# A Mamba, FFN and attention layer on eight cores: chunk 0's weights cast at once into idle buffers, post weights converted DRAM to DRAM, one channel per partition with 16 states in the free dimension

**Profile.** One profiled execution on the slowest core, in us unless ns is written; L12 is line 12 of the kernel. 1 busy time (PEld: TensorE's weight loads), 2 busy tenths in 40 slices (PEclk: granted clock), 3 DMA queues, 4 the chain that ended last, 5 costly groups with the idle time before them and its releaser, 6 DMA issues.

```text
span 3122.2 us, 53791 instructions; the slowest of 8 cores (3085.3 to 3122.2 us)
## 1 busy us (share of the span) xinstructions
PE 2056.7 (66%) x18464; PEld 1410.4 (45%) x18464; DVE 2151.4 (69%) x1818; ACT 1738.2 (56%) x2950; POOL 481.6 (15%) x904
## 2 busy tenths in 40 slices
PE   1333554465543678976878977868868678667868
PEld 0222222243332554643554644645644556435757
DVE  2007898668678588898788888888889788870020
ACT  1116775566444557676648577558668466550222
POOL 2221110111210111111111111111111111101211
PEclk9996776777876888997889989979979889878979
DMA  7756675979993687765688766777766756535545
GB/s 133 151 135 179 186 201 144 223 190 237 244 251 120 198 292 211 240 200 170 171 262 222 223 195 198 216 216 214 221 183 205 228 163 189 154 98 193 193 159 196
DMA packets 339085, 609.06 MB, mean 195 GB/s; under 512 B 42730, under 2 KB 209066, under 8 KB 338818
## 3 DMA queue, kind: packets, MB, share of 16 engines
q0 software_dynamic: 107312, 365.62, 40.1%
q1 hardware_dynamic: 231508, 240.01, 28.7%
HBM read 462.13 MB, written 80.97 MB: 174 GB/s over the span
## 4 chain that ended last, share of the span: by engine, by line
PE 41%; DMA 22%; ACT 15%; issue 8%; SPq 7%; DVE 6%; ACTq 0%; DVEq 0%; POOLq 0%
PE PB L1410 17%; PE PB L1457 10%; ACT dA L1141 7%; DMA d_xin<-xh 6%; PE FB L1301 5%; DMA x<-d_xin 4%; SPq L386 3%; DMA XS<-d_xs 3%; PE PB L1494 2%; DVE U L808 2%; DMA hT<-d_yg 2%; ACT L1141 2%; PE FB L1320 1%; SPq L462 1%; DMA d_xs<-xs 1%
## 5 line engine op out<-in xcount | busy, mean ns | idle before, releaser
L808 DVE TENSOR_TENSOR_SCAN U<-dA,U 128x3088 bf16<-128x3088 f32 (+1 forms) x192 | 1128.0, 5875 | 100.2 <-ACT dA L1141 99.8
L1141 ACT ACTIVATE dA<-DXR,Aq 128x384 f32<-128x384 f32 (+1 forms) x1536 | 742.2, 567 | 160.9 <-DVE U L808 81.8
L1410 PE MATMUL PB<-wp_sb,hT 128*128 128x256 bf16 x5120 | 609.1, 278 | 105.3 <-DMA hT<-d_yg 68.0
L1410 PEld LDWEIGHTS PB<-wp_sb,hT 128*128 128x128 bf16 x5120 | 509.9, 100 | 185.0 <-issue 115.1
L1457 PE MATMUL PB<-xnP,wp_sb 128*128 128x384 bf16 (+1 forms) x3072 | 543.0, 325 | 61.2 <-ACT hT L1229 60.9
L1301 PE MATMUL FB<-fxn,fw 128*128 128x384 bf16 (+1 forms) x1536 | 336.4, 379 | 154.6 <-ACT xs L1096 100.3
L655 POOL DMA_DIRECT2D wp_sb<-d_wp x392 | 207.2, 529 | 1406.8 <-PE PB L1457 744.5
L1457 PEld LDWEIGHTS PB<-xnP,wp_sb 128*128 128x128 bf16 x3072 | 313.2, 103 | 239.1 <-issue 102.7
L792 DVE TENSOR_TENSOR U<-DXR,bcB_sb 128x3072 bf16<-128x3072 bf16 (+1 forms) x192 | 302.1, 1576 | 160.0 <-DMA DXR<-DX 146.7
L1301 PEld LDWEIGHTS FB<-fxn,fw 128*128 128x128 bf16 x1536 | 167.6, 116 | 299.3 <-issue 243.9
L824 DVE TENSOR_TENSOR U<-U,bcC_sb 128x3072 bf16<-128x3072 bf16 (+1 forms) x192 | 302.3, 1574 | 0.3
(11 more groups left out here) (123 smaller groups left out, 2205.5 us busy)
## 6 DMA issues: line engine op xcount, KB each, us to landing
wp_sb<-d_wp POOLq DMA_DIRECT2D x392, 512.0 KB, 5.0
DXR<-DX SPq DMA_DIRECT2D x256, 288.0 KB, 6.2
fw<-d_win POOLq DMA_DIRECT2D x160, 256.0 KB, 4.5
wp_sb<-d_qv POOLq DMA_DIRECT2D x60, 512.0 KB, 5.4
x<-d_xin SPq DMA_DIRECT2D x256, 99.0 KB, 3.7
DXR<-DX SPq DMA_DIRECT2D x128, 192.0 KB, 4.3
wp_sb<-wp POOLq DMA_DIRECT2D x40, 512.0 KB, 14.2
d_wp<-wp_sb POOLq DMA_DIRECT2D x40, 512.0 KB, 13.2
```

The source lines that it names most:

```text
L808: ve.tensor_tensor_scan(out=u, data0=dA[:, p % 2, 0:8 * (T + 2)], data1=u, initial=0.0, op0=ALU.mult, op1=ALU.add).then_inc(*at("scan", p))
L1141: a = ac.activation(out=seg(dA, p % 2, T)[:, 4 * h + j, 2:T + 2], in_=DXR[:, p % 3, h, 0:T], func=AF.Exp, scale=Aq[:, col:col + 1])
L1410: m = te.matmul(out=PB[:, b, q2 * 256:(q2 + 1) * 256], lhsT=lhs(pc * 8 + kk, j), rhs=w[:, kk * 256:(kk + 1) * 256], start=(pc == 0 and kk ...
```

**Starting point.**

- median time of 3 runs: 3146.64 us (3127.3 to 3203.66)
- profiled execution, its own time: 3123.76 us
- its span: 3122.2 us
- busy PE / DVE / ACT / POOL: 2056.7 / 2151.4 / 1738.2 / 481.6 us
- busy PE / DVE / ACT, share of the span: 66% / 69% / 56%
- moved by DMA: 609.06 MB
- DMA queue issued by POOL / by SP: 365.62 / 240.01 MB
- first and last scan start: 240.3 / 2786.1 us

**Reference program.**

```python
def _mamba_block(x, ...):          # x: [8, 2048, 1024], ED = 2048, N = 16 states, K = 15 taps, R = 64
    xn = layernorm(x) * gamma + beta
    xin, z = split(xn @ W_in.T + b_in)
    xc = silu(causal_depthwise_conv(xin, conv_w) + conv_b)
    dt_low, Bm, Cm = split(xc @ W_x.T)
    delta = softplus(dt_low @ W_dt.T + b_dt)              # [.., ED]
    A = -exp(A_log)                                       # [ED, 16]
    h = h * exp(delta[..., None] * A) + delta[..., None] * B[:, None, :] * xc[..., None]   # over time
    y = sum(h * C[:, None, :], axis=-1) + xc * D_param
    return x + (y * silu(z)) @ W_out.T + b_out

x = x + _mamba_block(layernorm(x), ...)
x = x + ffn(layernorm(x))          # 1024 -> 4096 -> 1024, exact GELU, and a small low-rank term
x = x + attention(layernorm(x))    # 16 heads in blocks of 64 tokens
x = x + ffn(layernorm(x))
```

**Modification.** In S a partition now holds one channel, and a half p has 8 of its 16 states in the free dimension. `DXR`, `Gm` and the replicating DMAs are gone; `bcB` and `bcC` hold 16 rows on all partitions and are loaded in halves; the sum over states is done with the 128 x 128 identity. The convolution's input is read from `xh` directly into `x4` (three buffers each), and 16 earlier tokens are projected again for each later chunk in place of the history in DRAM. Chunk 0's projection and convolution weights are cast in groups into buffers that are idle then (`wp`, `xnP`, `fw`, `XR`, `hT`) and stored from there. The post weights are converted from DRAM to DRAM by their own steps, and chunk 0 loads the converted copies. `NFW` goes from 4 to 6, the convolution weights from 2 buffers to 3, and the planner's constants and its model of DMA times are others.

```diff
         def x4_load(c):
-            sy.dma_start(out=d_xin[c, :, 16 + t0:16 + t0 + T], in_=xh[:, sl, 0:T]).then_inc(*at("xst%d" % sl, k, c, by=16))
...
             for s in range(4):
+                a = xh[32 * s:32 * s + 32, sl, 1:T + 13]
                 sy.dma_start(out=x4[:, sl, s, 0:T + 12],
-                             in_=bass.AP(d_xin.tensor, (c * 128 + 32 * s) * XP + 1 + t0, [[XP, 32], [1, 4], [1, T + 12]])
-                             ).then_inc(*at("x4%d" % sl, k, c, by=16))
+                             in_=bass.AP(a.tensor, a.offset, [a.ap[0], [1, 4], [1, T + 12]])
+                             ).then_inc(*at("xq%d" % sl, n, by=16))
...
-        def rep(g):
...
-                    sy.dma_start(out=DXR[:, p % 3, i, 0:3 * T // 2],
-                                 in_=DX[32 * s:32 * s + 32, g % 2, 0:3 * T // 2].rearrange("p (o t) -> p o t", o=1).to_broadcast((32, 4, 3 * T // 2))
-                                 ).then_inc(*at("rp%d" % (p % 3), p, by=16))
...
+        def bc_load(k, which, h):
...
+            sy.dma_start(out=dst[:, 8 * h:8 * h + 8, 0:T],
+                         in_=bass.AP(d_rows.tensor, (16 * which + 8 * h) * LT + t0, [[0, 128], [LT, 8], [1, T]])
+                         ).then_inc(*at(name, k, by=16))
...
+        for x, c in ((0, 0), (1, None), (2, 1), (3, 2), (4, None), (5, 3), (6, 4), (7, None)):
+            cast_x(*XG[x])
+            yield 0, 0.6
+            if c is not None:
+                cast_conv(*CG[c])
                 yield 0, 0.6
...
+    def gpsimd_S(gp):
+        for i, (kind, m) in enumerate(wkeep):
+            if i >= NK:
+                gp.wait_ge(*sv("wk%d" % (i % NK), i - NK))
+            gp.dma_start(out=psrc(kind, m, d_wp, d_qv), in_=psrc(kind, m, h_wp, h_qv)).then_inc(*at("wk%d" % (i % NK), i, by=16))
+            yield 0, 0.6
...
         def bxm(p):
-            ve.tensor_mul(out=seg4(U, p % 3, T)[:, :, :, 2:T + 2],
-                          in0=DXR[:, p % 3, :, T:3 * T // 2].bitcast(BF16).rearrange("p h (o t) -> p h o t", o=1).to_broadcast((128, 2, 4, T)),
-                          in1=bcB[:, :, 0:T].rearrange("p (o j) t -> p o j t", o=1).to_broadcast((128, 2, 4, T))).then_inc(*at("bx", p))
+            ve.tensor_mul(out=seg(U, p % 3, T)[:, :, 2:T + 2],
+                          in0=DX[:, (p // 2) % 2, T:3 * T // 2].bitcast(BF16).rearrange("p (o t) -> p o t", o=1).to_broadcast((128, 8, T)),
+                          in1=bcB[:, 8 * h:8 * h + 8, 0:T]).then_inc(*at("bx", p))
...
-                a = ac.activation(out=seg(dA, p % 2, T)[:, 4 * h + j, 2:T + 2], in_=DXR[:, p % 3, h, 0:T],
+                a = ac.activation(out=seg(dA, p % 2, T)[:, 4 * h + j, 2:T + 2], in_=DX[:, g % 2, 0:T],
                                   func=AF.Exp, scale=Aq[:, col:col + 1])
...
         def ysum(g):
-            for j in range(4):
-                for s in range(4):
-                    te.matmul(out=SB1[32 * s:32 * s + 32, 0:T], lhsT=Gm[:, :],
-                              rhs=seg(U, (2 * g + s // 2) % 3, T)[:, 4 * (s % 2) + j, 2:T + 2],
-                              start=(j == 0), stop=False, tile_position=(0, 32 * s))
             for h in range(2):
-                for s in range(4):
-                    m = te.matmul(out=SB1[32 * s:32 * s + 32, 0:T], lhsT=dg[:, g % 2, h * 128 + 32 * s:h * 128 + 32 * s + 32],
-                                  rhs=XS[:, g % 3, 0:T], start=False, stop=(h == 1), tile_position=(0, 32 * s))
+                for j in range(8):
+                    te.matmul(out=SB1[:, 0:T], lhsT=eye[:, :], rhs=seg(U, (2 * g + h) % 3, T)[:, j, 2:T + 2],
+                              start=(h == 0 and j == 0), stop=False)
+            for h in range(2):
+                m = te.matmul(out=SB1[:, 0:T], lhsT=dg[:, g % 2, h * 128:(h + 1) * 128], rhs=XS[:, g % 3, 0:T],
+                              start=False, stop=(h == 1))
             m.then_inc(*at("ym", g))
```

More of the change, by code:

```diff
@@ L64, with landing @@
         "yt": 2.2, "fx": 1.8, "xr": 1.8, "xo": 1.8}
[L67 to L71, removed]
+def landing(gives, e, end, pipe):
+    q = 0 if e == "SP" else 1
+    gone = end - pipe[2]
+    if gone > 0.0:
+        both = min(pipe[0], pipe[1])
+        if gone >= 2 * both:
+            pipe[0], pipe[1] = (max(0.0, pipe[i] - both - (gone - 2 * both)) for i in (0, 1))
+        else:
+            pipe[0], pipe[1] = pipe[0] - gone / 2, pipe[1] - gone / 2
+        pipe[2] = end
+    cost = 0.0
+    seen = []
+    for g in gives:
+        n = g[0].rstrip("01234")
+        if n not in seen:
+            seen.append(n)
+            cost += PIPE.get(n, 0.3)
+    pipe[q] += cost
+    return end + pipe[q] + min(pipe[q], pipe[1 - q]) + 2.0
@@ L89, in plan_order @@
+    WINDOW = {"SP": 0.051, "POOL": 2.127, "DVE": 1.929, "ACT": 1.763, "PE": 0.068}
     pos = {}
@@ L276, in build_program @@
     NT = [t // 128 for t in chunks]
-    late = [("x", 0)]
+    late = [("x", c) for c in range(LX)]
     for c in range(16):
-        if c < 15:
-            late.append(("x", c + 1))
+        if c + LX < 16:
+            late.append(("x", c + LX))
         late.append(("z", c))
@@ L321, in wname, with wx0, wz0, wc0 @@
     def wname(n):
-        return ("wc%d" if plist[n][0] == 0 and plist[n][1] not in ("1b", "2b") else "wp%d") % (n % NW)
+        return "wp%d" % (n % NW)
+    wkeep = [("o", m) for m in range(8)] + [("1a", m) for m in range(16)] + [("2a", m) for m in range(16)]
+    wkeep += [("q", m) for m in range(8)] + [("v", m) for m in range(4)]
+    kidx = {w: i for i, w in enumerate(wkeep)}
     def seg(buf, sl, T):
         return buf[:, sl, 0:8 * (T + 2)].rearrange("p (s t) -> p s t", s=8)
-    def seg4(buf, sl, T):
-        return buf[:, sl, 0:8 * (T + 2)].rearrange("p (h j t) -> p h j t", h=2, j=4)
+    XG = [("fs0", 0, 1), ("fs1", 1, 2), ("fd0", 2, 4), ("fd1", 4, 6), ("fd2", 6, 8), ("fd3", 8, 10), ("ft0", 10, 13),
+          ("ft1", 13, 16)]
+    ZG = [("za0", 0, 1), ("zb0", 1, 3), ("zc0", 3, 6), ("zc1", 6, 9), ("ze0", 9, 13), ("zc2", 13, 16)]
+    CG = [("ca0", 0, 1), ("cb0", 1, 4), ("cb1", 4, 8), ("cb2", 8, 12), ("cb3", 12, 16)]
+    xgroup = {c: n for n, a, b in XG for c in range(a, b)}
+    zgroup = {c: n for n, a, b in ZG for c in range(a, b)}
+    cgroup = {c: n for n, a, b in CG for c in range(a, b)}
+    def wx0(a, b):
+        if b <= 10:
+            return wp.rearrange("p a b -> p (a b)")[:, a * 1024:b * 1024]
+        if b <= 13:
+            return xnP.rearrange("p a b -> p (a b)")[:, (a - 10) * 1024:(b - 10) * 1024]
+        return fw.rearrange("p a b -> p (a b)")[:, (a - 10) * 1024:(b - 10) * 1024]
+    def wz0(a, b):
+        if b <= 3:
+            return fw.rearrange("p a b -> p (a b)")[:, a * 1024:b * 1024]
+        if b <= 13:
+            return wp.rearrange("p a b -> p (a b)")[:, (a - 3) * 1024:(b - 3) * 1024]
+        return xnP.rearrange("p a b -> p (a b)")[:, (a - 13) * 1024:(b - 13) * 1024]
+    def wc0(a, b):
+        if b <= 12:
+            return XR.rearrange("p a b -> p (a b)").bitcast(BF16)[:, 512 * a:512 * b]
+        return hT[:, 16 * chunks[0] + 512 * (a - 12):16 * chunks[0] + 512 * (b - 12)]
     def kc(g):
@@ L405, in z_store @@
                 yield 0, 0.06
-            yield from x4_load(0)
+            for c in range(LX):
+                yield from x4_load(c)
             for c in range(16):
[L409 to L415, removed]
+                if c + LX < 16:
+                    yield from x4_load(c + LX)
+                if k:
+                    yield from xs_store(c)
+            for h in range(2 if k else 0):
+                if h == 0:
+                    sy.wait_ge(*sv("fm", k, "z", 15))
                     sy.wait_ge(*sv("xss0", k, 14))
@@ L481, in sync_S @@
         dg_load(0)
[L482 to L487, removed]
+        for which in range(2):
+            for h in range(2):
+                bc_load(0, which, h)
+                yield 0, 0.06
         for g in range(NU):
@@ L495, in sync_S @@
                 yield k, 0.06
+            if c == 15 and k + 1 < NCH:
+                bc_load(k + 1, 0, 0)
+                yield k, 0.06
             if g + 1 < NU:
-                rep(g + 1)
-                yield k, 0.25
                 dg_load(g + 1)
@@ L593, in keep_conv, with cast_x @@
-        def keep_conv(c):
-            gp.wait_ge(*sv("cc%d" % (c % 2), 0, c))
-            gp.dma_start(out=d_cw[c, :, :], in_=cw[:, c % 2, :]).then_inc(*at("cs%d" % (c % 2), 0, c, by=16))
-        for i in range(32 + 2):
-            if i < 32:
-                cast(i)
-                yield 0, 0.6
-            if i < 16:
-                cast_conv(i)
-                yield 0, 0.6
-            if i >= 2:
-                keep(i - 2)
-                yield 0, 0.6
-            if 1 <= i <= 16:
-                keep_conv(i - 1)
-                yield 0, 0.6
+        def cast_x(name, a, b):
+            gp.dma_start(out=wx0(a, b).rearrange("p (c t) -> p c t", t=1024),
```

(115 more changed lines are left out.)

289 lines of the change are left out of this document (132 added, 157 removed), and 11 rows, old and new, of the table SEMS.

**Outcome.** Run time went up by 5.8%.

The change made the kernel slower: 3340.68 us median of 4 runs (3314.17 to 3403.05) against 3136.97 us of the kernel before (3125.12 to 3203.66, with a fourth run beside the three above); the ratio is 1.058 with a 95% interval of 1.051 to 1.065. Medians given here include runs in which one half of the chip ran at a lower clock; the ratios and intervals leave those out, and where the trace is of such a run, a core of the other half is read. The profiled execution spans 3315.4 us, 193 us more than the 3122.2 us of before.

A forecast was written before the change was run, and what follows sets the result against it. The prediction took weight transfers to bound the start and VectorE, the busiest engine, the scan stretch, with TensorE's longer sum partly on the path: 3147 - 100 - 150 + 60 = about 2955 us, predicted as 2950 us, range 2840 to 3060 us.

The forecast's parts named there:

- a few us: B and C loads at chunk borders, of fourfold size and split in halves, were to cost a few us.
- 100 us go at the start: Before the first scan at 240.3 us: 12.6 MB of float32 weights at 137 GB/s take 92 us, so 100 us go.
- The forecast of 140 us: Start of the first scan: 92 us of weights, about 45 us for first statistics, last convolution, B and C.
- 150 us out of VectorE's idle time: Middle: no 146.7 us wait for delta's replication, shorter convolution steps, ready post weights; 150 us less, as other waits step in.
- the tail stays, some 336 us: After the last scan: the stretch to the end, some 336 us, was to stay unchanged.
- 60 us for the longer sum: TensorE's state sum: 1536 full matmuls, 272 us against 87.8 us; a third of the added 184 us on the path.
- The prediction's strongest rival: TensorE paces later chunks, conversions crowd transfers, half the start's gain stays: about 3230 us; slower by over 2% had chance 0.06.
- the forecast of 0.94: Whole kernel: the predicted time of about 2950 us set against the kernel before, taken as 3147 us.

**Why the prediction was wrong.**

The prediction was 2950 us: 100 us off the start, 150 us off VectorE's idle time, 60 us back for TensorE. The kernel took 1.058 times as long as before, and 3315.4 us in the profiled execution. Below, P stands for the output projection, FFN and attention part, `xs` for the convolution's output and the gate, and a conversion is one copy of 512 KB of post weights from float32 to bfloat16, from DRAM to DRAM.

- **The main cause: the B and C loads, sized as "a few us".** The prediction counted only that the loads grow fourfold and come in halves. It took no account of how they read. Each of the 128 partitions fetches 8 rows of 512 or 768 bytes that lie 4096 bytes apart in DRAM, and one such load lands after 18 to 44 us (median), against 5.8 and 9.2 us for the loads of C before. Four of them per chunk hold up all that SP has queued behind them: in the first chunk SP took 27.4 us to issue the two for C, and 8.3 us with the rows contiguous. With only the row distance changed from 4096 to 4608 bytes (same bytes, same pieces, same program order) C at 256 tokens landed in 9.4 us in place of 44.3 us, and the kernel fell from 1.058 to 1.003 of before (0.9993 to 1.0058). That is 0.0556 x 3137 = 174 us, all but some 8 us of the loss. With the rows contiguous it was 0.9988. VectorE's waits named after B and C were just 86 us; its waits for the `xs` loads behind them fell by another 47 us with contiguous rows, and that the rest too was work that SP's queue delivered late is my reading. Before, the rows stood at the same 4096 bytes, but each partition read 4 in place of 16 of them, a row went to 32 partitions in place of 128, and VectorE waited 12.5 us for B and 0.3 us for C. Why this distance is slow inside the memory isn't shown by any run.

- **Step "100 us go at the start": it measured 6 us.** The prediction took the transfer rate of the casts as the limit, 12.6 MB at 137 GB/s in 92 us. The casts were in fact quicker: they were issued from 8.9 us on, and POOL saw the last projection weights of chunk 0 land by 58.8 us. The 12.6 MB were float32 bytes, set against a rate that counts the bfloat16 bytes written: with 44 conversions cut to 64 columns the bytes moved fell by 22 MB and those read from DRAM by 45 MB. In the rate's own bytes it is 6.3 MB, 46 us. What the sum lacked is what the batch does to the small transfers beside it. The changed kernel's chain shows it (start, us, what):

```profile
42.54 40.70 DMA fxr<-x
...
96.03 17.55 DMA x<-xh
...
184.98 19.38 DMA x<-xh
```

  The first tile of tokens (`fxr`) takes 40.7 us to land behind casts, in place of 6.3 us in the kernel before, and shifted convolution inputs (`x`) take 17 to 19 us, where their median is 3.9 us, beside the stores of the cast weights, the casts of the projection's other half and the first conversions. The first scan came at 233.9 us; with contiguous rows at 220.9 us; with 44 of 52 conversions also cut to 64 columns at 205.8 us. With the conversions only moved behind chunk 0's casts and stores in POOL's order it came at 182.8 us, and VectorE then waited 111.2 us for C beside them. The forecast of 140 us was never near.

- **Step "150 us out of VectorE's idle time": the wait named was removed, and others took its place.** The 146.7 us for the replication are gone. One wait of 122.5 us came, where the kernel before waited 5.0 us: VectorE stands at chunk 2's first statistics until chunk 1's projection has ended, and its last store of `xs` took 28.6 us amid a burst of conversions. With contiguous rows and the conversions nearly removed this wait fell from 124.0 to 68.2 us and the kernel took 3032.86 us, 0.969 of before. The conversions cost about 95 us in that form; the prediction had them only as a rival. The 68.2 us that remain of the wait stand where the program order has the statistics ahead of chunk 0's last scans; no run changed that order.

- **Step "the tail stays, some 336 us": it grew to 407 us.** Windows from the last scan's start to the end, before and after:

```profile
2786.00:3122.00 336.00, 261.77 (x2428) 216.34 (x2427) 40.35 (x59) 66.97 (x98) 56.47 (x107) 0.88 0.56 184
```

```profile
2908.00:3315.00 407.00, 296.86 (x2873) 240.68 (x2871) 63.88 (x88) 87.23 (x122) 60.17 (x114) 0.84 0.49 161
```

  TensorE has 2873 matmuls left there in place of 2428. Neither fast loads (404 us, 3131.2 - 2727.5), nor nearly no conversions (405 us), nor a quarter of the sum over states (400 us) shortened it by more than 7 us, so it is a loss of its own: with contiguous rows the start gains 19 us and the stretch from first to last scan 39 us, and the tail's 68 us take it all back. That the new program order leaves more of P of the fifth chunk behind is my reading; no run changed the order alone.

- **Step "60 us for the longer sum": right in size.** The sum's busy time rose by 294.1 - 87.8 = 206 us, against 184 us forecast. With fast loads, leaving out three quarters of the sum, 206 us again, gained 59 us by the spans and 78 us by the ratios; with slow loads 45 us. A part of the 206 us doesn't count because the other matmuls then took 52 us more, at a mean granted clock of 0.827 in place of 0.841.

The prediction's strongest rival, 3230 us with all of TensorE's 184 us on the path and conversions that crowd the transfers, had the right side. TensorE, its main reason, wasn't the main cause; its crowding by conversions was found, and the slow loads of B and C weren't in it.

What stays open: how much of the gap between the 0.9988 with contiguous rows and the forecast of 0.94 is due to the program order, and whether the kernel before would gain from another row distance too. Neither was tried.

**What to carry to other kernels.**

Price a DMA by its access pattern, above all one that fans a few DRAM rows out to all partitions: 4096 bytes between the rows cost here 4.7 times the transfer (other distances but 4608 bytes and contiguous rows weren't tried), and a padded row or a contiguous layout costs nothing to try. A wait named after a slow load is only part of its price, since whatever is queued behind it on the same issuing engine is late too. When you divide bytes by a rate, check which bytes the rate counts. Before moving bulk transfers "into idle time", look at which small transfers stand beside them: a batch that ends sooner can still start the compute no sooner.

**What the runs showed of the hardware.**

The distance of rows in DRAM changed a load's landing time 4.7 times (44.3 to 9.4 us) at equal bytes and pieces. With 4608 bytes between the rows the trace shows 190 to 357 GB/s in most slices while the four loads of chunk 0 were under way, with 4096 bytes 55 to 64 GB/s between 205 and 265 us, on DMA engines that count as busy for only 25 to 40% of the time. The highest slice, 357 GB/s, agrees with the Trainium skill's page "HBM Reference", section "Specifications (TRN2)", which gives about 358 GB/s per core when both cores of a pair stream.

Beside 18 conversions of 512 KB, and behind slow loads of C, a load of 64 KB on another queue took 133 us to land; without the conversions it took 31.2 us.

With three quarters of the sum's matmuls left out the mean granted clock of TensorE was lower, 0.808 in place of 0.831 with slow loads and 0.827 in place of 0.841 with fast ones, and the matmuls that were left took 53 and 52 us more in all.
